# Adaptive-norm block with a state-space scan and local attention on eight cores: ScalarE's order ahead of the scan, and the first scores of a layer ahead of the second chunk's norms

**Profile.** How to read it: one execution, slowest core, us unless ns; L and a number is a source line. 1 busy time by engine, 2 the same in 40 slices (tenths; PEclk the granted TensorE clock), 3 DMA queues, 4 the chain that set the end, 5 groups by cost and what they waited for, 6 DMA issues and landing times.

```text
span 507.2 us, 7159 instructions; the slowest of 8 cores (504.3 to 507.2 us)
## 1 busy us (share of the span) xinstructions
PE 403.1 (79%) x2116; PEld 249.2 (49%) x2124; DVE 424.6 (84%) x766; ACT 346.6 (68%) x596; POOL 346.1 (68%) x269
## 2 busy tenths in 40 slices
PE   7899357777777777777777777788997988997986
PEld 4745334444444444444444444446555866556863
DVE  2747999999999999999999999966678957578853
ACT  2139668888888888888888888861456833535831
POOL 1260199999999999999999999971643423442320
PEclk9799659999999999999999999998899999998999
DMA  7801543343433433533334333100630000030000
GB/s 161 249 1 22 188 146 125 120 146 124 146 123 119 140 124 115 146 125 145 122 125 146 127 124 125 43 0 2 227 83 2 1 1 1 1 85 0 1 1 23
DMA packets 17032, 46.96 MB, mean 93 GB/s; under 512 B 2402, under 2 KB 5140, under 8 KB 16740
## 3 DMA queue, kind: packets, MB, share of 16 engines
q1 hardware_dynamic: 16532, 46.11, 28.2%
q0 software_dynamic: 176, 0.33, 0.4%
q10 hardware_dynamic: 288, 0.08, 0.1%
HBM read 44.11 MB, written 0.57 MB: 88 GB/s over the span
## 4 chain that ended last, share of the span: by engine, by line
DVE 35%; PE 26%; issue 21%; POOL 11%; DMA 3%; ACT 1%; DVEq 1%; SPq 0%; POOLq 0%; ACTq 0%
DVE arena L1179 13%; DVE arena L1188 11%; POOL arena L1491 9%; DVE arena L1171 4%; PE ps L629 3%; PE ps L688 3%; PE ps L630 2%; PE ps L637 2%; PE ps L426 2%; DMA ident<-in_k_ident 2%; PE ps L724 2%; PE ps L502 1%; PE ps L494 1%; DMA arena<-b_rows 1%; PE ps L698 1%
## 5 line engine op out<-in xcount | busy, mean ns | idle before, releaser
L1491 POOL TENSOR_TENSOR arena<-arena 128x836 f32<-128x836 f32 x128 | 248.6, 1966 | 26.7 <-DVE arena L1144 26.7
L1188 DVE TENSOR_TENSOR_SCAN arena<-ps,arena 128x580 f32<-128x580 f32 x128 | 181.9, 1421 | 2.4
L874 ACT ACTIVATE ps<-arena 128x1024 f32<-128x1024 f32 x128 | 143.2, 1119 | 40.7 <-DVE arena L1188 31.7
L568 PE MATMUL ps<-ident,arena 128*128 128x128 f32 x512 | 82.3, 284 | 71.2 <-DVE arena L1188 55.4
L575 PE MATMUL ps<-arena,ident 128*128 128x512 f32 x256 | 132.4, 599 | 0.1
L568 PEld LDWEIGHTS ps<-ident,arena 128*128 128x128 f32 x512 | 54.9, 143 | 133.6 <-DVE arena L1188 107.1
L884 ACT ACTIVATE arena<-ps,arena 128x256 f32<-128x256 f32 x256 | 105.1, 460 | 3.1 <-PE ps L568 3.1
L1179 DVE SCALAR_TENSOR_TENSOR arena<-ps,arena 128x444 f32<-128x444 f32 x128 | 76.1, 595 | 0.5 <-DVE arena L1171 0.5
L1543 POOL TENSOR_TENSOR arena<-arena 128x512 f32<-128x512 f32 x18 | 18.8, 1042 | 37.0 <-DVE arena L1336 37.0
L575 PEld LDWEIGHTS ps<-arena,ident 128*128 128x128 f32 x256 | 39.1, 193 | 0.9 <-ACT arena L884 0.9
L582 PEld LDWEIGHTS ps<-arena,ident 128*128 128x128 f32 x128 | 24.1, 188 | 31.1 <-issue 12.6
(11 more groups left out here) (198 smaller groups left out, 563.0 us busy)
## 6 DMA issues: line engine op xcount, KB each, us to landing
arena<-b_rows SPq DMA_DIRECT2D x64, 512.0 KB, 3.6
arena<-c_rows SPq DMA_DIRECT2D x8, 272.0 KB, 4.5
arena<-arena SPq DMA_DIRECT2D x4, 512.0 KB, 5.5
first_weights<-in_k_tables SPq DMA_DIRECT2D x1, 1280.0 KB
arena<-in_k_tables SPq DMA_DIRECT2D x1, 1280.0 KB
first_weights<-in_ffn_wqkv SPq DMA_DIRECT2D x1, 768.0 KB
arena<-in_ffn_wqkv SPq DMA_DIRECT2D x1, 768.0 KB
xT<-in_x SPq DMA_DIRECT2D x2, 256.0 KB, 4.8
```

Source lines behind the costliest of these rows:

```text
L568: mm = pe.transpose(bank[:, b * DI + m * P:b * DI + (m + 1) * P], hst[G % STATES][:, m, tokens], ident[:])
L874: act.activation(decay(m), steps[:, m, :], ACT.Exp, scale=A[:, m, G:G + 1]).then_inc(s["da_ok"], 1)
L1188: dve.tensor_tensor_scan(hst[G % STATES][:, m, :], decay(m)[:, WARM:], dBu[G % 3][:, m, WARM:], start[:, G % 2, m:m + 1], ALU.mult, ALU.ad ...
L1491: pool.tensor_tensor(dBu[G % 3][:, m, EARLY:], du[:, m, EARLY:], B_row[G % ROWS_B][:, EARLY:], ALU.mult)\
```

**Starting point.**

| what | us |
|---|---|
| time, median of 3 runs (lowest, highest) | 512.11 (510.92, 513.02) |
| the profiled execution: time, span of its slowest core | 510.51, 507.2 |
| VectorE busy, whole span | 424.6 (84%) |
| TensorE busy, whole span | 403.1 (79%) |
| ScalarE, GpSimd busy, whole span | 346.6, 346.1 (68% each) |
| first `inject` on GpSimd begins | 61.53 |
| first scores of the first layer (matmuls begin; last group of projections ended 380.7) | 382.15 |
| first scores of the second layer | 455.33 |
| four operations of `norm_piece`, second chunk, first layer | 384.05 to 385.95 |

**Task.**

```python
h = _layernorm(x) * (1 + ca) + sa
x = x + ga * mamba(h, ...)
h = _layernorm(x) * (1 + cb) + sb
x = x + gb * ffn(h, ...)

# mamba: delta = softplus(dt_r @ W_dt + b_dt); A = -exp(A_log)
# Bm, Cm are columns of u @ W_xproj
def step(h, inputs):
    d_t, B_t, C_t, u_t = inputs
    dA = exp(d_t[:, :, None] * A)
    h = h * dA + (d_t * u_t)[:, :, None] * B_t[:, None, :]
    y_t = einsum('bdn,bn->bd', h, C_t)
    return h, y_t

# ffn: two layers of
q = l2norm(q) * qs; k = l2norm(k) * ksc
q, k = rotary_xpos(q, k)
o = local_attention(q, k, v)          # windows of 64, each looks one window back
x = x + o @ wo
x = x + (a * gelu(g)) @ w2 + b2       # a, g from the layer-normed x @ w1 + b1
```

**Change tried.** Ahead of the scan, ScalarE does the Relu of the first half and the two operations on `A` after the second of three spans (not after all three), copies the rows of B and C itself after the two logarithms (VectorE did it between two series), and does the Relu of the second half after those copies. In the layers, `scores(l, 0)` stands after the last values and inverse pieces of the projection steps and before the last `norms`, and it waits for the halves of step 14 in both layers. ScalarE does `exps(l, 0)` before `norm_roots(l, 1)`; VectorE does the four `norm_piece` operations of the second chunk in step g = 1 after `row_max(l, 2)`, where they stood in g = 0 before `row_max(l, 1)`; the query norms, inverses and scaled keys of the second chunk move from g = 1 to g = 2.

```diff
--- before.py
+++ after.py
@@ -145,7 +145,7 @@
 QUERY_NORMS_AT = 12
 INV_AT = {12: (0, 1), 13: (2, 3)}
 SCALED_AT = {13: (0, 1), 14: (2, 3)}
-LATE_INV_AT = {1: range(0, 4)}
+LATE_INV_AT = {2: range(0, 4)}
 
 PREPARE_AT = range(11, 17)
 
@@ -679,7 +679,7 @@
                 n = NWIN * l + w
                 pe.wait_ge(s["exp_ok"], n + 1)
                 if w < 2:
-                    pe.wait_ge(s["halves_ok"], STEPS * l + STEPS - 2 + n % 2 + 3)
+                    pe.wait_ge(s["halves_ok"], STEPS * l + STEPS - 2 + 3)
                 if (w + 1) % CWIN in (0, 1):
                     pe.wait_ge(s["k_ok"], PAIRS * (NC2 * l + (w + 1) // CWIN + 1) + 1)
                 pe.matmul(ps[:, n % 2, :], ident16[:], mask[:, min(w, 1), :], start=True, stop=False,
@@ -774,6 +774,8 @@
                         inverse(l, f)
                     for t in VALUES_AT.get(st, ()):
                         values(l, t)
+                    if st == STEPS:
+                        scores(l, 0)
                     if st and st % PAIRS == 0:
                         norms(l, st - 1)
                     if st == QUERY_NORMS_AT:
@@ -781,7 +783,6 @@
                     for piece in FFN_IN_PROJ.get(st, ()):
                         if l:
                             ffn(l - 1, *piece)
-                scores(l, 0)
                 for g in range(NWIN + 3):
                     if g + 1 < NWIN:
                         scores(l, g + 1)
@@ -838,6 +839,10 @@
                                         (0, ps[:, 1, :], slice(BANK, L), (s["xc_ps"], 2))):
                 act.wait_ge(*ready)
                 act.activation(u[:, m, cols], src, ACT.Silu, bias=at["conv_b"][:, m:m + 1]).then_inc(s["u_ok"], 1)
+            def relu_steps(m):
+                act.activation(banks(2 - 2 * m), banks(2 - 2 * m), ACT.Relu, bias=at["b_dt"][:, m:m + 1])\
+                    .then_inc(s["sp_relu"], 1)
+
             table(act, EXP)
             for k, (m, cols) in enumerate(SPANS):
                 y = spY[:, m, cols]
@@ -847,17 +852,20 @@
                 act.activation(y, y, ACT.Exp, scale=-1.0).then_inc(s["sp_y"], 1)
                 act.wait_ge(s["sp_y"], k + 1)
                 act.activation(spT[:, m, cols], y, ACT.Identity, scale=-0.25, bias=epsv[:, 4:5]).then_inc(s["sp_t"], 1)
-            for m in range(HALVES):
-                act.activation(banks(2 - 2 * m), banks(2 - 2 * m), ACT.Relu, bias=at["b_dt"][:, m:m + 1])\
-                    .then_inc(s["sp_relu"], 1)
-            act.wait_ge(s["mamba_in"], 16 * len(mamba_loads))
-            own.done(act.activation(A, A, ACT.Exp))
-            own.wait()
-            act.mul(A, A, -1.0).then_inc(s["a_ok"], 1)
+                if k == 1:
+                    relu_steps(0)
+                    act.wait_ge(s["mamba_in"], 16 * len(mamba_loads))
+                    own.done(act.activation(A, A, ACT.Exp))
+                    own.wait()
+                    act.mul(A, A, -1.0).then_inc(s["a_ok"], 1)
             act.wait_ge(s["sp_y"], len(SPANS))
             table(act, LOG)
             for m in range(HALVES):
                 act.activation(spL[:, m, :], spY[:, m, :], ACT.Ln, bias=epsv[:, 1:2]).then_inc(s["sp_ok"], 1)
+            for ch in range(NC2):
+                act.wait_ge(s["bc_ps"], ch + 1)
+                act.copy(bc[:, ch * BANK:(ch + 1) * BANK], ps[:, 4 + ch, :]).then_inc(s["bc_ok"], 1)
+            relu_steps(1)
             table(act, SILU)
             act.wait_ge(s["z_ps"], 1)
             act.activation(zt.rearrange("p a n -> p (a n)"), banks(6), ACT.Silu).then_inc(s["zs_ok"], 1)
@@ -1000,10 +1008,10 @@
                         if l:
                             ffn(l - 1, *piece)
                 for g in range(NWIN + 3):
+                    if g < NWIN:
+                        exps(l, g)
                     if g == 0:
                         norm_roots(l, 1)
-                    if g < NWIN:
-                        exps(l, g)
                     if 2 <= g < NWIN + 2:
                         turned(l, g - 2)
                     if g == NWIN + 2:
@@ -1145,9 +1153,6 @@
 
             series(0)
             series(1)
-            for ch in range(NC2):
-                dve.wait_ge(s["bc_ps"], ch + 1)
-                dve.tensor_copy(bc[:, ch * BANK:(ch + 1) * BANK], ps[:, 4 + ch, :]).then_inc(s["bc_ok"], 1)
             series(2)
             for m in range(HALVES):
                 step_sizes(m)
@@ -1425,11 +1430,11 @@
                     if 1 <= g <= NWIN:
                         row_sum(l, g - 1)
                         row_rec(l, g - 1)
-                    if g == 0:
+                    if g + 1 < NWIN:
+                        row_max(l, g + 1)
+                    if g == 1:
                         for k in range(4):
                             norm_piece(l, 1, k)
-                    if g + 1 < NWIN:
-                        row_max(l, g + 1)
                     if g == min(LATE_INV_AT):
                         query_norms(l, 1)
                     for j in LATE_INV_AT.get(g, ()):
```

**After the run.** New time over old: 1.0076, so slower.

The changed kernel takes 515.72 us (515.44 to 516.64, four runs) against 512.03 us in the same session; the ratio is 1.0076, with a 95% interval of 1.0051 to 1.0100. That is 3.69 us slower, and outside the predicted range of 510.4 to 515.0. The profiled execution took 515.62 us; its slowest core, core 6, spans 513.6 us (core 6 was also the slowest before, with 507.2 us, and all rows of before are of it).

The account below looks back on a forecast made before the run. It took VectorE's chain and the row of B to gate the scan, and the second chunk's scaled keys to gate window 4. Terms 0.2 + 0.8 + 0 made about 1 us slower; forecast 512.8 us, range 510.4 to 515.0.

Parts of the forecast that it names:

- 0.2 us lost ahead of the scan: Ahead of the scan: VectorE about 0.3 us earlier, row of B near 61.5 us; 0, at most half a microsecond lost.
- 0.8 us in the first layer: First layer, window 4: last scaled key at about 393.1 us against 391.02, next scores 1.2 us later, net loss 0.8 us.
- 0 in the second: Second layer: scores of window 3 done before TensorE's slow stretch; between 0.7 us won and 0.7 us lost.
- its slow stretch: Second layer, TensorE: scores took 1.92 us instead of 1.05 at the full clock.
- the first broadcast row: Ahead of the scan: row of B lands near 61.5 us, 9.67 us after ScalarE's copies, where the scan starts today.
- The rival in the prediction: Both layers: bubble around window 3 removed, row of B sooner; 2.8 us won, 509.3 us; chance of faster 0.12.

**Why the prediction of 512.8 us was wrong.**

The measured time is 515.72 us against 512.03 us before. **The main cause lies in the two layers**: with their half of the change alone the kernel took 514.48 us, 2.69 us more than the 511.79 us beside it. The half ahead of the scan alone gave 512.86 us, 1.07 us more. Together that is 3.76 us, against the 3.69 us of the whole change.

**Which terms failed.** The prediction added up 0.2 us lost ahead of the scan, 0.8 us in the first layer and 0 in the second (on 512.11 us that is 513.1; the 512.8 us it gave are 0.3 below its own sum). Ahead of the scan the loss was 1.1 us. From the last squares to the last exponentials, the mean of eight cores went from 25.1 to 27.6 us in the first layer and from 25.9 to 27.0 us in the second, 2.4 and 1.1 us more, in one profiled execution each. So all three terms were too small. The largest miss is the first layer, where the sum had the late keys but not the fall of TensorE's clock behind them; then the second layer, put at nothing because its slow stretch was taken to stay where it was; then the third row of B.

**The layers: what is late is the second chunk's keys.** Window 4 can't start before the keys of the second chunk are scaled, and everything behind it follows, at one window every 2.28 us once the pipeline is full. The change brings the first exponentials 0.87 us forward in the first layer and 1.08 us in the second, but VectorE's four norm operations of the second chunk now stand behind a row sum and two more row maxima, and start 5.83 us after the last squares instead of 2.85 and 3.07, with no idle time ahead of them. The last scaled key comes 12.0 us after the squares or later, before mostly at 9.8 to 10.3. Moving only VectorE's norm operations and the scaling back by one step, with the first scores left alone, took 518.09 us, 6.3 us more than before. Leaving them in their old step doesn't cure it: with the first exponentials put ahead of the norm roots on ScalarE, the roots start 3.5 us after the squares instead of 1.3 and 0.9, and VectorE's norm operations wait for them until 4.67 us. That kernel took 516.26 us against 511.26; its last keys came 11.5 to 12.2 us after the squares and those of the changed kernel 12.0 to 13.2, but it had 14.9 us of half clock in the two layers, against 9.4. So either half of the new order alone delays the keys, each through another engine. In the whole change it is VectorE's order that does it, as the norm roots are done 1.2 us before VectorE turns to them. And the time doesn't go by the keys alone: the clock has its share.

**The late keys were sized rightly for the first layer, and not for the second.** The prediction put the last key at 393.1 us, 11.9 us after the squares (measured 12.0 where the clock stayed full), and the loss of the first layer at 0.8 us. At full clock the stage is 25.3 us instead of 24.4: 0.9 us. For the second layer it said that the new order would have the scores of window 3 behind it before TensorE's slow stretch, so gain and loss would balance at 0. That failed. The slow stretch isn't fixed in time: on seven of eight cores it began 9.3 to 9.8 us after the last squares before and 11.9 to 12.9 us after them in the changed kernel, so it moved along with the wait for the keys. The second layer lost 1.0 to 1.1 us on these cores with as much half clock as before, and 0.7 us where the clock stayed full (25.3 us against 24.6 us, from the kernels with the added matmuls and with the old layers).

**The clock was missing from the sum.** In the first layer of the changed kernel the granted clock stood at 0.50, the 1.2 GHz level, for 3.4 to 6.8 us on every core; before, for 3.4 us on five cores and not at all on three. A stage with 3.4 us of it is 1.1 to 1.6 us longer. With nine matmuls a layer added in TensorE's idle time, the clock stayed full in the first layer on six cores, and their stage was 25.3 us instead of 26.8 to 28.1, though TensorE had more to do. That kernel took 514.61 us beside 511.26 us, which its interval doesn't separate from the changed kernel's; the mean span of its cores was 2.6 us above the kernel before, that of the changed kernel about 4.1 us, and it is this and the traces that carry the point. Over two traces with the old order of the layers and three with the new one, all without added matmuls, the two stages together are 2.8 us longer in the new order. Of these, 1.6 us (0.9 and 0.7) are the late keys at full clock and about 1.2 us is half clock: there was a little more of it (8.4 us against 7.0), and 3.4 us of it cost 1.3 to 1.6 us instead of 1.1 to 1.2. Not all half clock belongs to the change: with the old layers and only the new order ahead of the scan, the first layer had 5.1 us of it on average, against 2.1 in the kernel before, and the second 3.0 against 3.8. What places it is open.

The Trainium skill, in "TensorE: Matmul & The Clock Gate", section "HAM oscillation — how this bites in real kernels", says that pauses between bursts of matmuls bring the gated clock back to its lower level, and that each burst then starts cold. The trace agrees that matmuls behind the wait for the keys run at the lower level: the scores of window 4 took 1.91 us at 0.5 and 1.05 us at 1.0. It doesn't show a long pause, though: in the 10 us before the clock fell on core 6 TensorE never sat idle for more than 1.13 us at a time, and here the measurement decides.

**Ahead of the scan: the wrong row of B was watched.** The prediction took the first broadcast row as the gate, moved its landing by 5 us and found it just in time. On five of eight cores the first row was indeed in time; on the other three GpSimd's first product waited for it. The third row was late on all eight, and held VectorE up by 0.6 to 2.8 us. In the trace of before, the load of the third row of core 6 was issued at 51.5 us and took 8.8 us, so it was there at 60.3, and VectorE used it at 64.1: 3.8 us to spare. The change stores the rows 3.5 to 6 us later after TensorE's input projection (mean 4.6) and lets VectorE arrive 0.7 us sooner (median; 0.3 us was forecast), which uses that up. VectorE then waited 2.81 us on core 6, and the scan of the second state came 2.2 us later (median). With the copies put back on VectorE and the rest of the change kept, that wait was gone, the second state came 0.7 us sooner than in the kernel before, and the kernel took 513.22 us instead of 515.72. So the late copies cost about 2.3 us (3.69 us over the kernel before with them, 1.43 us without), and the rest of ScalarE's order wins about 1 us: 0.7 us where the scan starts, and 1.3 us by the times (513.22 against 514.48 us for the layers alone, whose intervals overlap). Predicted was 0 to 0.5 us of loss; the net is 1.1 us.

The Trainium skill's page "DMA: Bandwidth & Descriptors", section "Issuing engines are not separate DMA queues", says that transfers started by the scalar, sync or gpsimd engine run on the same 16 DMA engines and interleave. The trace fits: loads of 512 KB issued one behind the other at 52.77, 53.15 and 54.10 us took 5.9, 6.8 and 10.7 us to land.

**The rival in the prediction**, that a filled pipeline removes the bubble around window 3, came true only in its first half: the bubble left window 3 and came back, larger, in front of window 4.

**What to carry to other kernels.**

- When work is put ahead of something on an in-order engine, follow what stands behind it to its last consumer: here the first exponentials of the first layer came 0.9 us sooner, and the scores of the fifth window, behind which all others follow, 1.4 us later at the full clock (12.4 us after the squares instead of 11.0).
- A load issued in a row of loads is only as good as the last one that is needed. Compare landing and use for each of them, not for the first alone, and don't put the copy that feeds a store and a reload behind a table load and two long activations.
- A wait in front of matmuls costs twice when the granted clock falls with it. Read the clock of the stage on all cores, and count a slow stretch as something that moves with the waits, not as a fixed place on the time axis.

**What the runs showed of the hardware that was not expected.**

- The clock fell in the first layer of the changed kernel though TensorE's longest idle time in the 10 us before it was 1.13 us (core 6), and with nine bf16 matmuls of 512 columns more in the layer it stayed up on six of eight cores.
- The same 512 KB load of a row of B took 10.7 us from issue to landing as the fourth of a burst and 3.8 us as the median over the kernel.
- After the scan of the second state, eight cores and eight kernels took 268.8 us to its end, within 0.03 us.
